# Self attention's scores computed once and turned, in a decoder block on eight cores

**Profiler page.** The page is one execution under the profiler, slowest core; times in us unless marked ns, Lnnn a source line. Parts: engine busy times, 40 slices in busy tenths (PEclk is TensorE's granted clock), DMA queues, the critical chain, the costliest instruction groups (busy, mean ns, idle before and its releaser), DMA issues.

```text
span 65.7 us, 2589 instructions; the slowest of 8 cores (65.3 to 65.7 us)
## 1 busy us (share of the span) xinstructions
PE 58.6 (89%) x1024; PEld 37.7 (57%) x1024; DVE 46.7 (71%) x149; ACT 44.6 (68%) x94; POOL 36.8 (56%) x83
## 2 busy tenths in 40 slices
PE   1999998999999999999999999989999966839930
PEld 0325585774865765976887877766645421416710
DVE  2240879933713856759859969999999999999540
ACT  5305850993345565898999699789698757698620
POOL 4069279769999987932532602378833868700000
PEclk9999999999999999999999999999999999999997
DMA  0869861355201455000000000000000000000121
GB/s 0 90 164 267 315 229 52 84 77 69 29 0 32 97 69 61 5 5 0 10 5 0 0 10 0 0 0 10 0 0 0 10 0 0 0 0 0 40 66 54
DMA packets 2955, 3.04 MB, mean 46 GB/s; under 512 B 256, under 2 KB 2688, under 8 KB 2944
## 3 DMA queue, kind: packets, MB, share of 16 engines
q1 hardware_dynamic: 2944, 2.89, 20.1%
HBM read 1.84 MB, written 0.26 MB: 32 GB/s over the span
## 4 chain that ended last, share of the span: by engine, by line
PE 73%; DVE 13%; issue 5%; ACT 3%; POOL 2%; DVEq 0%
PE bank_pv L790 12%; PE bank_p L758 10%; PE bank_pv L813 9%; PE bank_a L868 3%; PE bank_b L802 3%; PE bank_p L728 3%; PE bank_p L713 3%; PE bank_p L741 3%; PE bank_p L679 3%; PE bank_b L830 2%; PE bank_c L758 2%; DVE z L977 2%; PE bank_b L858 2%; PE bank_p L683 2%; PE bank_a L901 2%
## 5 line engine op out<-in xcount | busy, mean ns | idle before, releaser
L813 PE MATMUL bank_pv<-zeros 128*128 128x512 bf16 x34 | 12.0, 459 | 1.4 <-DVE zeros L926 1.4
L1003 DVE TENSOR_REDUCE c_neg<-bank_p 128x4 bf16<-128x512 f32 x16 | 10.4, 683 | 0.1
L576 ACT ACTIVATE c_exp<-bank_p 128x512 f32<-128x512 f32 x16 | 9.0, 594 | 0.5 <-PE bank_p L758 0.3
L576 ACT ACTIVATE s_exp<-bank_p 128x512 f32<-128x512 f32 x11 | 6.4, 598 | 3.7 <-PE bank_p L758 3.7
L996 DVE TENSOR_REDUCE s_neg<-bank_p 128x8 bf16<-128x512 f32 x8 | 5.1, 683 | 2.3 <-PE bank_p L679 2.2
L813 PEld LDWEIGHTS bank_pv<-zeros 128*128 128x128 bf16 x34 | 3.9, 116 | 4.0 <-issue 1.9
L758 PE MATMUL bank_p<-ident_b,c_neg 128*128 128x128 bf16 x64 | 5.8, 220 | 0.1
L679 PE MATMUL bank_p<-s_km,s_q 32*32 32x256 f32 x96 | 5.3, 382 | 0.0
L790 PE MATMUL bank_pv<-c_exp,c_v 128*18 128x128 f32 x128 | 5.1, 276 | 0.1
L713 PE MATMUL bank_p<-s_qm,s_k 32*32 32x256 f32 (+1 forms) x88 | 5.0, 353 | 0.0
L758 PEld LDWEIGHTS bank_p<-ident_b,c_neg 128*128 128x128 bf16 x64 | 4.1, 99 | 1.3 <-DVE c_neg L1003 0.6
(11 more groups left out here) (158 smaller groups left out, 162.5 us busy)
## 6 DMA issues: line engine op xcount, KB each, us to landing
w<-in_w_second SPq DMA_DIRECT2D x1, 832.0 KB, 7.9
c_k<-c_kparts SPq DMA_DIRECT2D x12, 64.0 KB
c_kT<-in_ctx_t SPq DMA_DIRECT2D x1, 256.0 KB, 6.3
c_kn<-in_ctx_k SPq DMA_DIRECT2D x1, 256.0 KB, 8.2
out<-y_out SPq DMA_DIRECT2D x4, 64.0 KB, 1.5
w<-in_w_first SPq DMA_DIRECT2D x1, 193.0 KB, 3.7
x_in<-in_x SPq DMA_DIRECT2D x1, 192.0 KB, 5.1
x_in<-in_x SPq DMA_DIRECT2D x1, 64.0 KB, 2.0
```

Of the source, the lines that this page charges most:

```text
L576: nc.scalar.activation(exp[:, g % 2, i, :], bank[name][:], ACT.Exp, scale=SCALE)\
L813: mm(bank["pv"][:], zeros[:, 0:128], zeros[:], start=True, stop=True, skip_group_check=True)
L1003: V.tensor_reduce(c_neg[:, g, i * HPC:(i + 1) * HPC], bank[name][:].rearrange("p (j k) -> p j k", j=HPC), AX.X, ALU.max, negate=True).then ...
```

**Starting point.**

| what | value |
|---|---|
| time, median of 3 runs | 68.5 us (67.86 to 68.7) |
| the profiled execution | 67.46 us; its span on the slowest core 65.7 us |
| spans of the eight cores | 65.3 to 65.7 us |
| granted TensorE clock, mean | 0.993 to 1.000 by core |
| busy: TensorE, VectorE, ScalarE, GpSimd | 58.6, 46.7, 44.6, 36.8 us |
| self attention's exponentials | 16 of about 0.6 us on ScalarE |
| matmuls on zeros (warm) | 34, 12.0 us |

**Reference program.**

```python
def reference(x, ctx_1024, gamma, beta, W_qkv, W_out, w_gate, w_up, w_down):   # x, ctx: [32, 128, 128]
    x = x + self_attn(_layernorm(x), gamma, beta, W_qkv, W_out)
    x = x + cross_attn(_layernorm(x), ctx_1024, ctx_1024)
    x = x + ffn(_layernorm(x), w_gate, w_up, w_down)
    return x
# self_attn: layer norm with gamma and beta, q k v by W_qkv, 16 heads of 8 columns,
#   scores = where((col <= row) & (col >= row - 32), q k^T / sqrt(8), -inf),
#   out = (softmax(scores) v) W_out^T + its own input
# cross_attn: 16 heads, q = the normed x, k = v = ctx; |row - col| <= 128 holds for all pairs
# ffn: bitlinear(square(relu(bitlinear(h, w_gate))) * bitlinear(h, w_up), w_down), 128 -> 512 -> 128
# bitlinear: rows of the input rounded to 8 bits, weights rounded to -1, 0, 1 times their mean
```

**Modification.** Self attention's scores are formed once, with queries as rows. The negated maxima are added into the same banks by two matmuls of 512 columns for each item in place of 16 of 128. ScalarE takes the exponentials from there: two instructions of 128x512 for each item in place of four, since a band holds 64 keys for each head. TensorE turns them (sT: eight turns of 128x128), ScalarE copies the result from PSUM (stake: two copies of 128x512 in place of one of 128x256), and the products, 32 matmuls of 18 columns for each item, come out with queries as rows, in bank b, where VectorE normalises them at once. Step sOT, the masked queries (one instruction on VectorE and three on GpSimd) and the second masking are gone. The value array has another layout, with three overlapping spans of 64 tokens, one half of the rows for the even and one for the odd head of a pair; it is filled by eight copies on ScalarE in place of two, its zeros are set by GpSimd in two parts (one ScalarE instruction set a part of them before), and its ones by VectorE. The arrays x and context come laid out with the token first. Some waits that others cover are left out. The order is another, with 17 matmuls on zeros at the start in place of 19, and 4 near the end in place of 15.

```diff
--- before.py
+++ after.py
+SPANS = NB - 1
+BAND = 2 * HPC * NEAR
...
-    if step == "s2m":
-        return [SELF_BANKS[(CH * item + i) % len(SELF_BANKS)]]
+    if step == "sT":
+        return [f"p2{i}"]
     if step == "c2":
         return ["p20", "p21"]
-    if step in ("spv", "cpv"):
+    if step == "spv":
+        return ["b"] if i == 0 else []
+    if step == "cpv":
         return ["pv"] if i == 0 else []
     return LAST_FILLS.get((item, step), FILLS.get(step, []))
...
-        s_qm = sb("s_qm", [128, B, HPC, S])
         s_km = sb("s_km", [128, B, HPC, S])
-        s_v = sb("s_v", [128, B, H, PAIR])
+        s_v = sb("s_v", [128, B, SPANS, H // 2, PAIR])
         s_neg = sb("s_neg", [128, B, H], BF16)
-        s_exp = sb("s_exp", [128, 2, CH, HPC * S])
-        s_oT = sb("s_oT", [128, B, CH // 2 * S])
+        s_exp = sb("s_exp", [128, B, 2, BAND])
+        s_pT = sb("s_pT", [128, B, 2, BAND])
...
-            sp.dma_start(x_in[:, 0:GROUPS[0][1], :], x_v[:, 0:GROUPS[0][1], :]).then_inc(x_first, 16)
+            sp.dma_start(x_in[:, 0:GROUPS[0][1], :], x[:, 0:GROUPS[0][1], :]).then_inc(x_first, 16)
             sp.dma_start(w1[:], w_first).then_inc(w1_in, 16)
-            sp.dma_start(x_in[:, GROUPS[0][1]:B, :], x_v[:, GROUPS[0][1]:B, :]).then_inc(x_others, 16)
+            sp.dma_start(x_in[:, GROUPS[0][1]:B, :], x[:, GROUPS[0][1]:B, :]).then_inc(x_others, 16)
...
+                    items = slice(0, 1) if i == 4 else slice(1, B)
+                    G.memset(s_v[:, items].rearrange("p b w t (o c) -> p (b w t o) c", c=VALUES)[:, :, 0:HD], 0.0)\
+                        .then_inc(sv_set, 1)
...
-            def masked_queries(g, i):
-                if g == 0:
-                    return
-                pool.wait_ge(*projected("a", "qp", GROUP_OF[g]))
-                G.tensor_tensor(s_qm[:, g], by_heads(s_q[:, g * S:(g + 1) * S]), masks, ALU.mult).then_inc(qm_next, 1)
...
-                    nc.scalar.copy(s_v[:].rearrange("p b h c -> p (b h) c")[:, :, VALUES:PAIR],
-                                   zeros[:, 0:VALUES].unsqueeze(1).to_broadcast([128, B * H, VALUES]))\
-                        .then_inc(sv_zero, 1)
...
-            def v_take(p, i):
-                act.wait_ge(filled["c"], nth("c", "v", 0, p) + 1)
-                nc.scalar.copy(s_v[:, items_of(p), :, 0:HD].rearrange("p t h d -> p (t h) d"),
-                               bank["c"][:, 0:len(each_of(p)) * D].rearrange("p (a d) -> p a d", d=HD))\
-                    .then_inc(taken["c"], 1)
+            def v_take(g, odd):
+
+                act.wait_ge(filled["c"], nth("c", "v", 0, g) + 1)
+                if odd == 0:
+                    act.wait_ge(sv_set, 1 if g == 0 else 2)
+                    if g == 0:
+                        act.wait_ge(sv_ones, 3)
+                rows = slice(odd * HALF, (odd + 1) * HALF)
+                nc.scalar.copy(s_v[rows, g, :, :, odd * VALUES:odd * VALUES + HD].rearrange("p w t d -> p (w t) d"),
+                               bank["c"][rows, 0:SPANS * HALF].rearrange("p (a d) -> p a d", d=HD))\
+                    .then_inc(taken["c"] if odd else sv_even, 1)
...
+            def self_exps(g, i):
+                act.wait_ge(s_lessened[i], g + 1)
+                nc.scalar.activation(s_exp[:, g, i, :], bank[f"p1{i}"][:], ACT.Exp, scale=SCALE)\
+                    .then_inc(taken[f"p1{i}"], 1)
+
+            def self_take(g, i):
+                act.wait_ge(filled[f"p2{i}"], nth(f"p2{i}", "sT", i, g) + 1)
+                nc.scalar.copy(s_pT[:, g, i, :], bank[f"p2{i}"][:]).then_inc(taken[f"p2{i}"], 1)
...
-                        queries = s_q[group(r), g * S + b * WINDOW:g * S + (b + 1) * WINDOW]
-                        if b:
-                            last = mm(columns[block_(b)], queries,
-                                      s_km[group(r), g, :, (b - 1) * WINDOW:(b + 1) * WINDOW],
-                                      start=False, stop=True, skip_group_check=True)
-                        else:
-                            last = mm(columns[block_(b), :, WINDOW:NEAR], queries, s_km[group(r), g, :, 0:WINDOW],
-                                      start=False, stop=True, skip_group_check=True)
+                        last = mm(columns[block_(b)], s_q[group(r), g * S + b * WINDOW:g * S + (b + 1) * WINDOW],
+                                  s_km[group(r), g, :, first_key(b):first_key(b) + NEAR],
+                                  start=False, stop=False, skip_group_check=True)
...
-            def unseen_queries(g, r):
-
-                name = bank_of("s2m", g, r)
-                free(name, "s2m", r, g)
-                if g == 0:
-                    pe.wait_ge(ident_b_set, 1)
-                    pe.wait_ge(strip_set, CH - 1)
-                for b in range(NB):
-                    first = STRIP_ZERO - b * WINDOW
-                    mm(bank[name][block_(b), :], ident_b[group(r), group(r)],
-                       strip[group(r), first:first + S].unsqueeze(1).to_broadcast([ROWS, HPC, S]),
-                       start=True, stop=False, skip_group_check=True)
-
-            def near_keys(g, r):
-
-                pe.wait_ge(*projected("b", "kp", GROUP_OF[g]))
-                if g == 0:
-                    pe.wait_ge(*projected("a", "qp", 0))
-                else:
-                    pe.wait_ge(qm_next, g)
-                columns = bank[bank_of("s2m", g, r)][:].rearrange("p (c q) -> p c q", c=HPC)
-                for b in range(NB):
-                    first, end = b * WINDOW, min((b + 2) * WINDOW, S)
-                    mm(columns[block_(b), :, first:end], s_k[group(r), g * S + first:g * S + first + WINDOW],
-                       s_qm[group(r), g, :, first:end], start=False, stop=False, skip_group_check=True)
+            def less_self_maxima(g, i):
+
+                pe.wait_ge(s_maxed[i], g + 1)
+                mm(bank[f"p1{i}"][:], ident_b[:],
+                   s_neg[:, g, i * 2 * HPC:(i + 1) * 2 * HPC].unsqueeze(2).to_broadcast([128, 2 * HPC, NEAR]),
+                   start=False, stop=True, skip_group_check=True).then_inc(s_lessened[i], 1)
+
+            def self_turn(g, i):
+
+                free(f"p2{i}", "sT", i, g)
+                pe.wait_ge(taken[f"p1{i}"], nth(f"p1{i}", "s1m", 0, g) + 1)
+                for t in range(HPC):
+                    at = slice(t * 2 * NEAR, (t + 1) * 2 * NEAR)
+                    last = tr(bank[f"p2{i}"][:, at], s_exp[:, g, i, at], ident[:])
+                last.then_inc(filled[f"p2{i}"], 1)
+
+            def self_products(g, i):
+
+                if i == 0:
+                    free("b", "spv", 0, g)
+
+                pe.wait_ge(taken[f"p2{i}"], nth(f"p2{i}", "sT", i, g) + 1)
+                for t in range(HPC):
+                    pair = i * HPC + t
+                    for b in range(NB):
+                        first = t * 2 * NEAR + b * WINDOW
+                        last = mm(bank["b"][block_(b), pair * VC:pair * VC + PAIR],
+                                  s_pT[:, g, i, first:first + WINDOW], s_v[:, g, first_key(b) // WINDOW, pair, :],
+                                  start=True, stop=True, skip_group_check=True)
+                if i:
+                    last.then_inc(filled["b"], 1)
...
+                for w in range(SPANS):
+                    tokens = xnT[:, g * S + w * WINDOW:g * S + w * WINDOW + NEAR]
+                    for odd in range(2):
+                        last = mm(bank["c"][odd * HALF:(odd + 1) * HALF, w * HALF:(w + 1) * HALF], tokens,
+                                  by_half[:, odd], start=True, stop=True, skip_group_check=True)
...
     def of_core(core):
         items = slice(core * B, (core + 1) * B)
-        own = {"x": x[items], "ctx_k": ctx[items],
+        own = {"x": x[items].transpose(1, 0, 2), "ctx_k": ctx[items].transpose(1, 0, 2),
```

More of the change, by code:

```diff
@@ L85 @@
+htake.3 store.1 dn.2 dn.3 y.2 store.2 y.3 store.3
 """
@@ L137, in bank_of, with second_bank, second_fill @@
     return fills(step, i, item)[0]
[L140 to L145, removed]
+def second_bank(i):
+    return f"p2{i % 2}"
+def second_fill(g, i):
+    return nth(second_bank(i), "c2", i // 2, g)
 def wait(eng, sem, value):
@@ L173, in build @@
         taken = {n: sem(f"taken_{n}") for n in bank}
-        used = {a: sem(f"{a}_used") for a in "sc"}
+        c_used = sem("c_used")
         ident = sb("ident", [128, 128])
@@ L265, in build @@
         s_affined, s_based = sem("s_affined"), sem("s_based")
-        q_first = sem("q_first")
-        km_first, km_next, qm_next = sem("km_first"), sem("km_next"), sem("qm_next")
+        km_next, sv_even = sem("km_next"), sem("sv_even")
         s_halfway = sem("s_halfway")
+        s_maxed, s_lessened = ([sem(f"{n}_{i}") for i in range(2)] for n in ("s_maxed", "s_lessened"))
         s_norm = sem("s_norm")
@@ L377, in fillings @@
                              0.0).then_inc(slots_zero, 1)
-                else:
-                    G.memset(ones[:], 1.0).then_inc(ones_set, 1)
```

(68 more changed lines are left out.)

197 lines of the change are left out of this document (71 added, 126 removed).

**After the run.** The edit saved 0.8% of the run time.

| | before | after |
|---|---|---|
| time, median of 20 runs each | 67.96 us (67.42 to 72.98) | 67.39 us (66.81 to 71.1) |
| ratio after/before | | 0.992, 95% interval 0.9894 to 0.9947 |
| the profiled execution | 67.46 us | 67.35 us |
| spans of the eight cores | 65.3 to 65.7 us | 64.0 to 65.6 us |
| matmuls on zeros | 34, 12.0 us | 21, 8.6 us |

The kernel is 0.8% faster. The prediction was 64.0 us with a range from 61.8 to 66.4, so the direction was right, the size was wrong, and the range missed. Its starting point of 68.5 us, the median of three runs, was itself 0.5 us above the 67.96 us of twenty.

A forecast was written before the change was run, and what follows sets the result against it. The prediction took TensorE to bound 12 to 36 us; about 5 us saved over all items, 4.5 at most realised, gave 68.5 - 4.5 = 64.0 us, 8 times in 10 between 61.8 and 66.4 us.

The forecast's parts named there:

- TensorE is busy in all of 24 us from 12 to 36 us, so it bounds, and the stretch shrinks with its work: Self attention, 12 to 36 us: TensorE busy 24.00 us at full clock bounds the stretch, which shrinks to about 19.5 us.
- 1.1 to 1.4 us are saved for each item: TensorE's work for one item: some 3.5 us removed, less what is put in; about 5 us in all.
- The second masking and scores: TensorE work removed: multiplications busy for 5.0 us in 88 matmuls, much overlapped; estimated at 1.2 us for an item.
- the maxima: TensorE, each item: 16 short matmuls of about 1 us removed, two wide ones of about 0.4 us put in.
- Products: TensorE, each item: 32 products at 1.00 us removed, 32 narrow products of 0.5 to 1 us put in.
- turns: TensorE, each item: two turns at 0.37 us removed, eight at nearly half of that put in, about 1 us.
- values: TensorE, each item: 0.2 us more for the values.
- ScalarE gains almost nothing and lets 4.5 us through: ScalarE, 12 to 36 us: its 17.63 us, with gaps, allow about 19.5 us, so 4.5 us at most are realised.
- The later part moves forward and isn't shortened: From 40 to 52 us: VectorE is busy 11.55 of 12.00 us with unshrunk work, so this part only starts earlier.
- Clock in the last part: Adverse case: fewer matmuls on zeros let TensorE's clock fall; with serial items costs back everything, 69 us; slower by over 2%: 0.04.
- Serial items through maxima, subtraction and exponentials: Adverse case: two score banks held longer make items serial and TensorE wait; with the clock's fall, 69 us.

**Why the prediction was wrong in size.**

**Main cause.** The prediction took TensorE's work in the self attention stage as the one thing that sets the time, and had the change remove about 5 us of it, of which 4.5 would reach the end. The change removed 2.0 us, and almost none of it reached the end, because chains through other engines, nearly as long as TensorE's, took its place. From the normalising of items 1 to 3 to the first maxima of cross attention a core needed 19.90 us before, nearly all of it TensorE's chain. After the change it needed 20.30 us, and the chain was the way of cross attention's keys: splitting on GpSimd, 12 DMA issues of SyncE (7.7 to 8.0 us) and the last transfer (4.9 to 5.0 us). With the keys split earlier, and 15 matmuls on zeros near the end again, it was 19.62 us, of which 14.2 lay on TensorE and 4.9 on ScalarE. With half of the turns and products left out as well (some 2.0 us of TensorE's work in that stretch) it was 19.50 us, between 19.16 and 19.54 on all cores that kept their clock, and the chain lay mostly on other engines. So about 0.3 us came of the changed work where 4.5 were forecast. The 0.8% that was gained came mostly from something the prediction left out: x of items 1 to 3 was taken up 1.46 us earlier.

Step by step:

- *TensorE is busy in all of 24 us from 12 to 36 us, so it bounds, and the stretch shrinks with its work.* The first half fits the kernel before, whose chain lay on TensorE. The second half is the step that failed: being busy in 24.00 of 24.00 us says nothing of how far behind the other chains are. With less work TensorE was still busy for 22.82 us, and from the normalising on the first cross maxima came 0.40 us later, behind the keys. How much the kernel before would gain from less work on TensorE alone was not run.
- *1.1 to 1.4 us are saved for each item.* Too large: 0.50 us, from 4.93 to 4.43 us. The second masking and scores gave 0.84 us where 1.2 were taken, the maxima 0.36 where 0.6 were; a wide matmul costs 0.33 us (two took 0.66), not 0.2. Products (-0.28), turns (+0.71) and values (+0.27) came near to their terms, in part by luck: from the rows that the prediction used, four short matmuls in 0.33 us make 1.3 us for 16, where it took 1 (measured: 1.02), and two turns in 0.37 us make 1.4 us for eight at nearly half of that each, where it took 1 (measured: 1.00). The group of the second scores was busy for 5.0 us, but its matmuls ran beside those of the first scores in other parts of the array: the trace has both starting between 20.34 and 21.26 us. The Trainium skill, "TensorE: Matmul & The Clock Gate", section "Part 3: Packing small matmuls — row/col tiling", says that matmuls in different tiles of the array run at the same time; by that rule, too, such a group costs less than its busy time, and the trace agrees.
- *ScalarE gains almost nothing and lets 4.5 us through.* Its busy time came as forecast, 17.86 us of the 24 against 17.63 before. That it would let so much through does not fit the chain: with the keys early, 4.9 of the 19.62 us lay on ScalarE, 3.1 of them exponentials and copies of the turned exponentials, where before ScalarE had nothing of the stretch. No run took work off ScalarE, so what this costs is read from the chain and not measured.
- *The later part moves forward and isn't shortened.* Nearly right: from the first cross maxima to the last output 34.04 us before, and 33.40 after at full clock, with 33.3 to 33.5 us in every variant of the changed kernel. I have not found which step gave the 0.6 us.
- *What was not in the sum: x comes earlier.* Before, the statistics of items 1 to 3 stood behind the masked keys on VectorE and started at 7.36 us; after, they wait for x alone and start at 5.90 us. On core 4 the transfer of x took 4.2 us in place of 5.1, which is 0.9 of the 1.46 us; the rest is the order on VectorE. With x and context laid out by item again the statistics started up to 1.4 us later, and the last output came later by as much: from the one to the other it is 55.22 to 55.24 us on six of eight cores with x by token and on seven of eight with x by item.
- *What was not in the sum: the keys don't come earlier.* GpSimd starts to split the keys of cross attention later in the new order; the last of their DMAs is issued when it was before (22.84 against 22.93 us) and lands at 27.8 us, and TensorE, which is ahead of where it was, waits for it for 0.82 us (0.94 on the slowest core). Splitting them earlier removed the wait and took the ratio to 0.977.
- *Clock in the last part.* The prediction named it, together with serial items, as the way to 69 us. It came true in part: with 4 matmuls on zeros in place of 15, three of eight cores fell to half clock for a part of the 8 us from 56 to 64 us (a mean of 0.78 to 0.79 over them), and their last stretch took 34.1 in place of 33.4 us. In the profiled execution this cost the slowest core 0.7 us of the 1.7 that a core at full clock gained. With the 15 put back and the keys early, all cores kept the clock up to 62 us, and two runs took 66.0 and 66.4 us against 67.9 for the kernel before; with the keys early alone they took 66.5.
- *Serial items through maxima, subtraction and exponentials.* A loop through the maxima is not what it cost: without any maxima, in the same order, the two stretches were 19.62 and 33.47 us, as with them.

The balance of a core at full clock: 1.46 us from the earlier x, 0.28 from the changed work, 0.64 behind it, less 0.68 for the keys, is 1.70 us. The slowest core loses 0.7 of that to the clock, and another 0.7 because its first cross maxima came at 29.02 in place of 28.34 us, and ends at 63.12 us where the slowest before ended at 63.44.

What stays open is how much less the 19.6 us would be with the second chain shortened too. In the trace TensorE's turns, ScalarE's copies (1.07 us for two), the exponentials (1.10 us) and the next scores follow one another in the fixed order of issue, and ScalarE is the engine whose work was never reduced in a run. Two tries to open the loop over the score banks by moving the exponentials or detaching the maxima changed the order or the waits along with it, and told nothing.

**What to carry to other kernels.**

Before pricing what a change removes from a busy engine, find the two or three starts that divide the execution, and compare their distances core by core: a stretch that keeps its length to 0.02 us over most cores is set by a chain. An engine that is busy all through it, and on the chain, is what the kernel waits for now; what a saving there is worth depends on the next chain, and here that was 0.1 to 0.5 us behind. Price a step that shares the array by the time to the start of the next one, not by the busy time of its group. And when an order is made anew, look at what moved beside the change (inputs, side work such as the keys, matmuls that only keep the clock up), since here each of these was worth more to a core, 0.6 to 1.5 us, than the 0.3 us that the changed work brought.

**What the runs showed of the hardware.**

- A long wait of TensorE was often followed by a lower clock, and then cost more than itself. After 2.0 to 2.4 us of waiting for the keys seven of eight cores ran at 0.79 for the next 8 us, and their last stretch took 34.4 to 34.7 us; the eighth waited 2.43 us, kept a clock of 1.00, and took 33.44 us. After 1.33 us at 9 us one core went to 0.50 at 12 us; the waits of 0.59 to 0.94 us at 28 us were followed by a clock of 1.00. The Trainium skill, "TensorE: Matmul & The Clock Gate", section "HAM oscillation — how this bites in real kernels", tells of a clock that falls back to half because of waits between bursts of matmuls; the trace agrees in kind on the seven cores.
- The same program in the same tail keeps the clock on five cores and loses it on three, others in each execution (cores 0, 3 and 7 in the profiled one; mean clocks of 0.97 and less on cores 0, 1 and 5 in another). A time that is set by the slowest of eight cores pays for it nearly always: in 13 of the 14 executions that enter the ratio some core's mean clock was below 0.975.
- With x in a layout by item, the start of VectorE's statistics spread from 6.12 to 7.63 us over the cores, by token from 6.05 to 6.96, in one execution of each.
- The turns (128x128, f32) follow the clock: one started every 0.11 us at a granted clock of 1.00, and every 0.21 us at 0.50.
- At full clock the chains are very regular: in one kernel 33.46 to 33.48 us for the last stretch on all eight cores.
